# Expert layer: 32-column stationary weights from a per-tile ring, biases outside TensorE, and a paced token scatter

### What does this kernel compute?

```python
logits = h2 @ Wr + br
top1 = jnp.argmax(logits, axis=-1).reshape(-1)
xt = h2.reshape(-1, DIM)                       # DIM = 128
u = jnp.einsum('td,edf->tef', xt, W1) + b1     # 8 experts, 512 columns
u1, u2 = (u[..., :HID], u[..., HID:])          # HID = 256
act = u1 * jax.nn.sigmoid(u2)
y_all = jnp.einsum('teh,ehd->ted', act, W2) + b2
y = jnp.take_along_axis(y_all, top1[:, None, None], axis=1)[:, 0, :]
return x + y.reshape(batch, seq, DIM)
```

### What does the change do?

- **Hidden layer.** The tile's W1 is now the stationary side, in 4 x 4 strips of 32 columns, and the tokens move (128 columns). The bank then holds the hidden layer with hidden units on partitions, so nothing is turned, and bank 5 is no longer used by the stage. The output uses `strips` too, with the activated layer as weights.
- **Biases.** No bias products. ScalarE's tanh takes the halved gate bias as its per-partition bias, in two instructions of 128 columns; VectorE halves it first (`halve`), adds the other half's bias, multiplies, and adds the output bias (with a factor 0.5) where it copied. The bias parts, `B12`, `TE` and their loads and operations are gone.
- **Weights.** `W12` holds per expert one block of 128 x 900: W1, W2 and the biases. SyncE loads a block per tile into a ring of 6 (`WRING`), after reading the tile's expert number into a register. The first six are loaded after step 238, the later ones when the output of six tiles earlier has been read.
- **Order.** `tile_experts` moves from step 257 to step `EXPERTS` = 238 and is four operations shorter. The zeros go out without a wait for bias parts.
- **Scatter.** Each of the 16 token scatters of step n waits for the exponentials of step n-1.

```diff
+WRING = 6
+E_W2, E_B1, E_B2 = 2 * HID, 2 * HID + 2 * P, 2 * HID + 2 * P + 4
+WROW = E_B2 + P
+EXPERTS = SCATTER + 3
...
+        WS = [flat(QA, 2)[:, i * WROW:(i + 1) * WROW] for i in range(4)]
+        WS += [flat(KA, 2)[:, i * WROW:(i + 1) * WROW] for i in range(2)]
...
                 if name == "experts":
-                    sp.wait_ge(s_sc, 2 * at(FFN_SLOT + 1, 0))
-                    sp.dma_start(W1S, W1).then_inc(s_moe, 16)
-                    sp.dma_start(W2S, W2).then_inc(s_moe, 16)
+                    if k == 0:
+                        sp.wait_ge(s_sc, 2 * at(FFN_SLOT + 1, 0))
+                        sp.wait_ge(s_eid, 1)
+                    e = sp.value_load(EID[0:1, k:k + 1], min_val=0, max_val=NE - 1)
+                    if k >= WRING:
+                        read(sp, ("y", k - WRING))
+                    sp.dma_start(WS[k % WRING], W12[bass.ds(e, 1), :, :].rearrange("a p n -> p (a n)"))\
+                      .then_inc(s_we[k % WRING], 16)
...
+            events += [(EXPERTS + 1 if j < WRING else MOE0 + j - WRING + 3, "experts", j) for j in range(NT)]
...
+                    gp.wait_ge(s_ex, 2 * n)
                     gp.indirect_dma_start(XGD, bass.IndirectOffsetOnAxis(POS[:, t:t + 1], 0), H2T[:, t, :], None)\
...
-                        act.activation(SG[:, k % 2, :], PS[:, 4, HID:2 * HID], ACT.Tanh, scale=0.5).then_inc(s_us, 1)
-                        act.activation(UT[:, i % 2, :], PS[:, 5, 0:2 * P], ACT.Copy, scale=0.5).then_inc(s_ra, 1)
+                    act.wait_ge(s_hb, k + 1)
+                    for m in range(2):
+                        last = act.activation(SG[:, k % 2, m * P:(m + 1) * P], PS[:, 4, HID + m * P:HID + (m + 1) * P],
+                                              ACT.Tanh, bias=HB[:, k % 2, m:m + 1], scale=0.5)
...
-                    pe.matmul(PS[:, 4, :], TE[:, j, :], B12[:, 0:4 * P], start=True, stop=False)
-                    pe.matmul(PS[:, 4, :], XG[:, j // BPC % 3, j % BPC * P:(j % BPC + 1) * P],
-                              W1S[:, bass.ds(e, 1), :].rearrange("p a n -> p (a n)"),
-                              start=False, stop=True).then_inc(s_fl, 1)
-                        last = pe.transpose(PS[:, 5, m * P:(m + 1) * P], UA[:, i % 2, m * P:(m + 1) * P], ID)
+                    pe.wait_ge(s_we[j % WRING], 16 * (j // WRING + 1))
+                    tokens = XG[:, j // BPC % 3, j % BPC * P:(j % BPC + 1) * P]
+                    for m in range(2 * HID // P):
+                        hidden = slice(m * P, (m + 1) * P)
+                        last = strips(PS[:, 4, hidden], WS[j % WRING][:, hidden], tokens)
                     last.then_inc(s_fl, 1)
...
-                    pe.matmul(bank, TE[:, i, :], B12[:, 4 * P:5 * P], start=True, stop=False)
                     for m in range(2):
-                        last = pe.matmul(bank, UT[:, i % 2, m * P:(m + 1) * P],
-                                         W2S[:, bass.ds(experts[i], 1), m, :].rearrange("p a n -> p (a n)"),
-                                         start=False, stop=m == 1)
+                        last = strips(bank, UT[:, i % 2, m * P:(m + 1) * P],
+                                      WS[i % WRING][:, E_W2 + m * P:E_W2 + (m + 1) * P], start=m == 0, stop=m == 1)
...
+                        dve.tensor_tensor(UA[:, k % 2, :].rearrange("p (m n) -> p m n", m=2),
+                                          PS[:, 4, 0:HID].rearrange("p (m n) -> p m n", m=2),
+                                          WS[k % WRING][:, E_B1:E_B1 + 2].unsqueeze(2).broadcast_to([P, 2, P]), ALU.add)\
+                           .then_inc(s_ua, 1)
-                        dve.scalar_tensor_tensor(UA[:, k % 2, :], SG[:, k % 2, :], 1.0, PS[:, 4, 0:HID],
+                            filled(dve, ("y", k - 2))
+                        dve.scalar_tensor_tensor(UT[:, k % 2, :], SG[:, k % 2, :], 1.0, UA[:, k % 2, :],
                                                  ALU.add, ALU.mult).then_inc(s_rd, 1)
+                        if k + 1 < NT:
+                            halve(k + 1)
-                        dve.tensor_copy(YS[:, i % YRING, :], PS[:, 7, 0:P]).then_inc(s_rd, 1)
+                        dve.scalar_tensor_tensor(YS[:, i % YRING, :], PS[:, 7, 0:P], 0.5, WS[i % WRING][:, E_B2:E_B2 + P],
+                                                 ALU.mult, ALU.add).then_inc(s_rd, 1)
+            def halve(k):
+                dve.wait_ge(s_we[k % WRING], 16 * (k // WRING + 1))
+                dve.tensor_scalar(HB[:, k % 2, :], WS[k % WRING][:, E_B1 + 2:E_B1 + 4], 0.5, None, ALU.mult).then_inc(s_hb, 1)
...
-                if n == MOE0 - 3:
+                if n == EXPERTS:
                     tile_experts()
```

More of the change, by code:

```diff
@@ L275, with build @@
 NL = 912
-K_ID, K_TRI, K_CM, K_EARLIER, K_BEFORE, K_RANK, K_TOK, K_SPARE, K_TILE, K_J, K_OWN = 0, 128, 256, 768, 904, 968, 976, 992, 1015, 1038, 1054
-NK = 1062
-def build(nc, x, front, late, const, W1, W2, b1, b2, out):
+K_ID, K_TRI, K_CM, K_EARLIER, K_BEFORE, K_RANK, K_TOK, K_SPARE, K_TILE, K_J = 0, 128, 256, 768, 904, 968, 976, 992, 1015, 1038
+NK = 1054
+def build(nc, x, front, late, const, W12, out):
     with ExitStack() as ctx:
@@ L468, in build @@
         s_xs = sem("expert_tokens_loaded")
-        s_moe = sem("expert_weights_loaded")
+        s_we = [sem(f"expert_weights_loaded_{a}") for a in range(WRING)]
+        s_hb = sem("expert_gate_bias_halved")
+        s_ua = sem("expert_bias_added")
         s_yi = sem("output_rows_ready")
@@ L596, in event @@
                     shift(k)
[L597 to L600, removed]
+                if name == "zeros":
                     sp.wait_ge(s_zz, 1)
@@ L624, in _ @@
             events += [(n + 1, "shift", k) for n, ws in SHIFT_AT.items() for _, k in ws]
-            events += [(50, "biases", 0), (at(FFN_SLOT + 1, 2), "experts", 0), (SCATTER + T + 1, "tokens", 0),
+            events += [(50, "zeros", 0), (SCATTER + T + 1, "tokens", 0),
                        (at(NG - 1, 7), "x", 0), (MOE0 + NT + 2, "y", 0)]
+            events += [(EXPERTS + 1 if j < WRING else MOE0 + j - WRING + 3, "experts", j) for j in range(NT)]
             for _, name, k in sorted(events):
@@ L861, in work @@
                        .then_inc(s_ra, 1)
-                if name == "M":
-                    if k < NT:
-                        filled(act, ("up", k))
-                        if k >= 2:
-                            read(act, ("up", k - 2))
-                        act.activation(SG[:, k % 2, :], PS[:, 4, HID:2 * HID], ACT.Tanh, scale=0.5).then_inc(s_us, 1)
-                    if 1 <= k <= NT:
-                        i = k - 1
-                        filled(act, ("ut", i))
-                        if i >= 2:
-                            filled(act, ("y", i - 2))
-                        act.activation(UT[:, i % 2, :], PS[:, 5, 0:2 * P], ACT.Copy, scale=0.5).then_inc(s_ra, 1)
+                if name == "M" and k < NT:
+                    act.wait_ge(s_hb, k + 1)
+                    filled(act, ("up", k))
+                    if k >= 2:
+                        read(act, ("up", k - 2))
+                    for m in range(2):
+                        last = act.activation(SG[:, k % 2, m * P:(m + 1) * P], PS[:, 4, HID + m * P:HID + (m + 1) * P],
+                                              ACT.Tanh, bias=HB[:, k % 2, m:m + 1], scale=0.5)
+                    last.then_inc(s_us, 1)
             for n in range(END):
@@ L886, in _ @@
                 if n == at(NG - 1, NS - 1):
-                    filled(act, ("up", NT - 1))
+                    read(act, ("y", NT - 1))
                     for c in range(NC):
@@ L1150, in _ @@
                     c = PROJECT_AT[n]
-                    read(pe, ("ut" if c else "up", NT - 1))
+                    if c == 0:
+                        read(pe, ("up", NT - 1))
+                    else:
+                        pe.wait_ge(s_mr, UNITS * NA)
                     project_first(c, 4 + c)
@@ L1394, in tile_experts @@
                 link(dve.tensor_scalar(EIDF[:, :], EIDF[:, :], float(NE - 1), None, ALU.min))
[L1395 to L1401 removed]
+                dve.tensor_copy(EID[:, :], EIDF[:, :]).then_inc(s_eid, 1)
             def output_rows():
```

54 lines of the change are left out of this document (9 added, 45 removed).

### Where does the old version spend its time?

How to read it: one execution, slowest core, us unless ns; L and a number is a source line. 1 busy time by engine, 2 the same in 40 slices (tenths; PEclk the granted TensorE clock), 3 DMA queues, 4 the chain that set the end, 5 groups by cost and what they waited for, 6 DMA issues and landing times.

```text
span 824.8 us, 26975 instructions
## 1 busy us (share of the span) xinstructions
PE 749.0 (91%) x11419; PEld 332.5 (40%) x11419; DVE 555.1 (67%) x1450; ACT 580.0 (70%) x682; POOL 183.6 (22%) x356
## 2 busy tenths in 40 slices
PE   1388999999999999999999999988998999999994
PEld 1233333433443444444444444433443443444443
DVE  6886436888787777767787777767788676232216
ACT  1177887777778887888778877766675787666672
POOL 4353131110220122002201120201123532133231
PEclk9999999999999999999999999999999999999997
DMA  4222431005220002001200030000400114000003
GB/s 120 60 74 71 134 119 61 3 2 117 68 85 3 2 21 59 2 3 36 83 3 4 16 103 2 3 2 3 155 2 8 42 35 100 14 15 17 17 23 98
DMA packets 30925, 36.79 MB, mean 45 GB/s; under 512 B 6206, under 2 KB 26078, under 8 KB 30550
## 3 DMA queue, kind: packets, MB, share of 16 engines
q1 hardware_dynamic: 29414, 32.23, 13.2%
q0 software_dynamic: 1248, 2.57, 1.0%
q10 hardware_dynamic: 144, 0.27, 0.1%
HBM read 24.45 MB, written 10.24 MB: 42 GB/s over the span
## 4 chain that ended last, share of the span: by engine, by line
PE 72%; DVE 16%; ACT 5%; issue 5%; DMA 1%; POOL 0%; POOLq 0%; DVEq 0%; ACTq 0%
PE PS L1003 25%; PE PS L981 22%; PE PS L951 13%; DVE MP L1319 5%; ACT PR L884 5%; PE PS L910 3%; PE PS L1029 3%; PE PS L1046 2%; DVE PS L1316 1%; PE PS L1013 1%; PE PS L1028 1%; DVE KA L1240 1%; PE PS L1037 1%; DVE OT L1339 1%; DMA XN<-in_x 1%
## 5 line engine op out<-in xcount | busy, mean ns | idle before, releaser
L884 ACT ACTIVATE PR<-PS 128x1024 f32<-128x1024 f32 (+1 forms) x576 | 530.8, 975 | 141.0 <-PE PS L981 138.7
L981 PE MATMUL PS<-QA,KA 74*32 74x512 bf16 (+3 forms) x5120 | 334.3, 351 | 9.5 <-ACT PR L884 8.9
L1319 DVE TENSOR_REDUCE MP<-PS 128x1 f32<-128x512 f32 x384 | 255.0, 689 | 76.1 <-PE PS L951 74.9
L1003 PE MATMUL PS<-PR,VA 128*18 128x512 f32 (+3 forms) x2560 | 287.5, 532 | 1.4 <-POOL PR L705 1.0
L951 PE MATMUL PS<-KA,QA 72*32 72x512 bf16 (+3 forms) x2560 | 230.2, 352 | 14.7 <-DVE MP L1319 8.6
L705 POOL TENSOR_SCALAR_AFFINE_SELECT PR<-PR 128x256 f32<-128x256 f32 x256 | 102.0, 416 | 464.2 <-ACT PR L884 458.7
L981 PEld LDWEIGHTS PS<-QA,KA 74*32 74x32 bf16 x5120 | 126.6, 97 | 170.6 <-ACT PR L884 76.3
L1316 DVE CUSTOM_DVE_ANT_0 PS<-PS,CON 128x128 f32<-128x128 f32 (+3 forms) x256 | 124.1, 502 | 46.4 <-PE PS L951 43.0
L951 PEld LDWEIGHTS PS<-KA,QA 72*32 72x32 bf16 x2560 | 70.2, 95 | 133.7 <-DVE MP L1319 56.7
L1003 PEld LDWEIGHTS PS<-PR,VA 128*18 128x18 f32 x2560 | 71.8, 99 | 52.1 <-issue 14.5
L1462 DVE SCALAR_TENSOR_TENSOR FC<-FC,PS 128x256 f32<-128x256 f32 x23 | 9.7, 421 | 62.6 <-ACT FC L867 62.6
(11 more groups left out here) (176 smaller groups left out, 390.0 us busy)
## 6 DMA issues: line engine op xcount, KB each, us to landing
QA<-q_parts SPq DMA_DIRECT2D x96, 96.0 KB
KA<-k_parts SPq DMA_DIRECT2D x48, 96.0 KB
QA<-in_W SPq DMA_DIRECT2D x1, 2048.0 KB, 8.2
q_parts<-QA SPq DMA_DIRECT2D x4, 384.0 KB, 2.6
q_parts<-KA SPq DMA_DIRECT2D x4, 384.0 KB, 3.7
expert_tokens<-ZERO SPq DMA_DIRECT2D x1, 1483.5 KB, 10.6
QA<-expert_tokens SPq DMA_DIRECT2D x1, 1483.5 KB, 8.9
KA<-k_shared SPq DMA_DIRECT2D x48, 24.0 KB
```

Of the source, the lines that this page charges most:

```text
L884: act.activation(PR[:, (2 * n + p) % RING, :, 0:w], PS[:, 2 * p:2 * p + 2, 0:w], ACT.Exp)\
L981: last = pe.matmul(PS[r:r + STRIP, hh, start:start + CH - q0], KA[0:ROWS, b, kb // BPC, 0 if ffn else hh, key:key + STRIP], QA[0:ROWS, b, ...
L1003: last = pe.matmul(PS[STRIP * hh:STRIP * hh + 2 * VW, 6, q0:CH], VA[:, slot % 2, kb, hh, VW * (1 - place):VW * (3 - place)], PR[:, (2 * n ...
L1319: dve.reduce_max(top, bank, AX).then_inc(s_mr, 1)
```

### How fast was the old version?

| | us |
|---|---|
| median of 3 runs | 827.5 |
| lowest and highest | 827.0 and 828.07 |
| profiled execution | 826.54 |
| span of its instructions | 824.8 |

### What happened to the run time?

New time over old: 0.9685, so faster.

| | before | changed |
|---|---|---|
| median, us (8 runs each) | 827.25 | 800.24 |
| lowest and highest | 822.23 and 828.19 | 798.31 and 803.45 |
| profiled execution | 826.54 | 805.08 |
| span | 824.8 | 803.3 |

The ratio is 0.9685 (95% interval 0.966 to 0.971): 27.0 us off, to 800.24 us, where 801.1 was forecast.

What follows compares the result with a forecast made beforehand. The prediction took TensorE's work to bound the expert stage, steps 260 to 284. Its terms: 826.5 - 27.1 (steps) + 2.0 (transposes) - 1.4 (bias parts) + 1.1 (expert numbers) = 801.1 us, range 797.0 to 807.0.

Steps and rivals of the forecast that it cites:

- Plain step: Expert stage, steps without transposes: 3.05 us against 4.23, 1.18 less; 23 whole steps give 27.1 us off.
- the seam: Expert stage, value products: 0.87 us where 32-wide strips follow, against 0.97 before a 128-wide product, 0.10 us per step.
- without the seam 24.8: Lower bound for the 23 expert steps: 23 x 1.08 = 24.8 us off if the seam gains nothing.
- Ten steps with transposes: Expert-stage steps keeping a 128-wide piece: seams and a bank wait, 0.2 us each, +2.0 us, bounds 0 and 4.
- 0.6 us to spare: Expert stage, loop from hidden bank to hidden bank: slack before TensorE wants the bank again, tanh starting at 2.67 us.
- Loads: 23 weight loads, one per tile: 6.3 us to land, 8.65 us available, so cost nothing.
- Rival 3: Weight-load ring late: 837 us at 15 us a load, 815 at 11.1; slower form 3%, milder form 4%.
- Scatter wait 0: Sixteen token scatters on POOL: their new wait for the previous step's exponentials costs 0.
- operations at step 257 worth 0: Taking the eight expert-number operations on VectorE away from step 257, beside ScalarE-bound steps, gives 0.
- Bias parts -1.4: Step 56: four VectorE operations go, and TensorE's 1.36 us of idling with them; -1.4 us, bounds 0 and 2.7.
- Expert numbers +1.1: Four VectorE operations moved to step 238, where TensorE already waits for VectorE: +1.1 us, bounds 0 and 1.15.
- Rival 1: New idling at step 238 lowers TensorE's clock once more, for 6.4 us: price 3.1 us, 804.2 us; 10%.

Runs made afterwards that it cites:

- e2: Changed kernel with the output product alone as two products with 128-wide weights, hidden layer still in strips: 809.94 us.
- e3: Changed kernel with VectorE's addition of the hidden bias done once more, into a spare tile, ahead of the real one: 806.78 us.
- e9: Kernel before, with the four bias-parts operations left out of VectorE's step 56 and POOL clearing the parts instead: 826.14 us.
- e5: Changed kernel with the first maxima unit of step 236 computed eight times instead of once, to fill TensorE's wait: 798.37 us.
- e8: Changed kernel with the first maxima unit of step 236 computed eight times and the expert numbers back at step 257: 797.77 us.
- e11: Kernel before, with the first maxima unit of step 236 computed eight times instead of once: 824.97 us.
- e1: Changed kernel with hidden layer and output both as products with 128-wide weights again, in place of strips: 808.69 us.

### Why was the prediction right, and where it wasn't?

- **Plain step: right.** 3.05 us forecast, 3.04 measured; 23 x 1.19 against 23 x 1.18.
- **Its parts: right in time, not shown in reason.** 0.87 and 0.44 us for the strips are there, and 0.86 for the values. But the prediction counted 0.29 us for cheaper products and 0.10 us for the seam as an extra. In e2 one wide product left in a plain step takes back 0.31 of the 0.33 us, so the products' prices don't add up, and its bound "without the seam 24.8" rests on a split that the runs don't bear out.
- **Ten steps with transposes: too low.** From the first to the last output scatter 93.62 - 70.07 = 23.55 us went, where 22 x 1.18 - 2.0 = 24.0 were forecast. So the loss at these steps is about 2.4 us and not 2.0. Its mechanism is there: in the step with transposes shown above the output product starts when ScalarE has emptied bank 7. The partial blocks ahead of the first output are worth 1.07 (filled and with late numbers, 67.51 against 68.58 before), for the 23rd step's 1.18.
- **"0.6 us to spare" in the loop: missed.** 0.22 were (e3). The tanh began 2.90 us after the scores (722.35 - 719.45) and not 2.67; two tanh took 0.63, not 0.56. The late start goes with the strips: it comes 0.30 us after the next product has begun behind them (722.35 - 722.05), where the prediction lets it start with the end of the exponentials, 0.06 behind. In e3 ScalarE is done with the exponentials 0.48 us before its tanh, and still the tanh starts 0.32 behind the strips (719.65 - 719.33). The conclusion that TensorE stays the bound held by that small rest.
- **Loads: right, with a wrong price.** Medians of 3.4 to 3.8 us, and one of 4.7, in place of 6.3, against 8.65. Rival 3 never came near.
- **Scatter wait 0, operations at step 257 worth 0: right.** Before and after, the scores of steps 257 to 260 lie at the same distances, 2.90, 1.81 and 2.22 us before and 2.91, 1.81 and 2.21 now.
- **Bias parts -1.4: right,** 1.3 (e9).
- **Expert numbers +1.1: right in size,** 1.08 (e5 against e8), and hidden only when the clock is already low: in the first profile TensorE lost just 0.17 us there.
- **Rival 1, the clock: right as a mechanism, mis-sized.** It was a single second fall for 3.1 us. In the profiles the first fall varies from nothing to 20.5 us, and e2 and e3 have a second. The argument against it, that the clock stayed at 1.00 after the idling at 187, holds for one execution only: e11 idles there in the same way and falls.

The clock behind that idling in e11 (timeline, then windows):

```profile
188.26 0.35 PE L957 MATMUL PS<-KA,QA 72*32 72x384 bf16 x4 [1.35 <-DVE MP L1325]
```

```profile
188.00:192.00 4.00, 3.56 (x48) 1.50 (x52) 3.04 (x10) 2.05 (x2) 0.25 (x1) 0.71 0.39 109
192.00:196.00 4.00, 4.00 (x36) 1.24 (x32) 2.08 (x3) 2.05 (x2) 0.40 (x1) 0.50 1.23 188
```

By the clean parts the change is worth 23.55 + 1.07 + 1.31 - 1.08 = 24.9 us, where the sum of the prediction has 25.4. The medians differ by 27.0. So that 801.1 us came out within 0.9 of the median is partly luck: the forecast started from a profiled execution 0.7 us under the median of 827.25, and 2 us of the gain belong to no term of it. The fall behind step 236 doesn't explain them, since with the gap filled in both kernels the medians still differ by 26.6. Other falls of the clock may: e11's load at 473.92 is 3.3 us late, behind the idling at step 56, and before's own profile has a fall at 540 to 550 us (granted 0.83) that the first profile of the changed kernel lacks, though e2 has it. How often each happens in the timed runs the traces don't tell, and the mean granted clock of a run doesn't order their times (0.971 at 798.31 us, 0.987 at 800.52), so this stays open.

### What carries over to other kernels?

Price narrow weights by the whole step and not by the single product: here the one 128-wide product left in a plain step took back 0.31 of the 0.33 us, so most of the gain came only with the last wide piece gone. Undo one part of a change before crediting it: the strips bring 5.20 of the 23.55 us. Cut profiles at instructions that both kernels have, since medians of executions with different clocks hide differences of 1 us that the segments show. Where TensorE idles behind a chain of small VectorE operations, as for 1.35 or 1.70 us here, look at the granted clock that follows, price it, and try to fill the gap with repeated work.

### What was not expected of the hardware?

- In a plain step two 128-wide products in a row cost 0.33 us more than strips, a single one 0.31 (e1, e2).
- After the same 1.7 us of idling TensorE ran for 0, 3.4, 6.8, 17.1 or 20.5 us at the lower clock; with 1.5 us of repeated products in that gap it was 0 in three profiles of three. Behind later idling of 0.32 and 0.86 us the clock stayed in e5 and fell in e2.
